# A windowed-attention and gated-FFN layer on eight cores: head outputs in groups of eight, small products on another engine, more PSUM banks before the first scores, and new slots

**Profile.** How to read it: one execution, slowest core, us unless ns; L and a number is a source line. 1 busy time by engine, 2 the same in 40 slices (tenths; PEclk the granted TensorE clock), 3 DMA queues, 4 the chain that set the end, 5 groups by cost and what they waited for, 6 DMA issues and landing times.

```text
span 765.5 us, 15975 instructions; the slowest of 8 cores (756.0 to 765.5 us)
## 1 busy us (share of the span) xinstructions
PE 624.0 (82%) x4680; PEld 325.0 (42%) x4680; DVE 561.7 (73%) x1241; ACT 538.3 (70%) x1060; POOL 194.8 (25%) x140
## 2 busy tenths in 40 slices
PE   1578789888898899999999998843699879797992
PEld 0234345444455444545555454421454334343441
DVE  3443388988988989898988888857548948849333
ACT  2125288879788889888988898743686586685773
POOL 4350111312321321332133213530102221301313
PEclk9998999999999999999999999985699999999997
DMA  7997286886668677687778777999953073070502
GB/s 184 172 178 128 41 156 97 166 139 133 140 122 153 125 135 150 130 165 140 153 130 165 136 154 126 144 160 181 214 159 133 33 238 120 13 237 27 191 19 94
DMA packets 201828, 104.93 MB, mean 137 GB/s; under 512 B 181008, under 2 KB 184208, under 8 KB 201744
## 3 DMA queue, kind: packets, MB, share of 16 engines
q1 hardware_dynamic: 194128, 89.23, 54.2%
q0 software_dynamic: 7616, 14.68, 12.3%
HBM read 56.70 MB, written 17.30 MB: 97 GB/s over the span
## 4 chain that ended last, share of the span: by engine, by line
PE 36%; DVE 18%; issue 12%; DVEq 9%; DMA 9%; ACT 8%; POOL 3%; ACTq 3%; SPq 1%; POOLq 0%
PE PS L438 16%; DMA PT<-Pn 5%; PE PS L454 5%; DVE sneg L632 4%; PE PS L571 4%; DVEq L702 3%; PE PS L542 3%; ACT Pn L802 3%; PE PS L583 2%; DVE tmpAB L613 2%; PE PS L473 2%; PE PS L431 2%; DVE tmpAB L610 2%; POOL kqnat L958 2%; DMA wbig<-wqkv 2%
## 5 line engine op out<-in xcount | busy, mean ns | idle before, releaser
L632 DVE CUSTOM_DVE_ANT_0 sneg<-PS,mqs 128x640 f32<-128x640 f32 (+1 forms) x272 | 219.3, 811 | 66.4 <-PE PS L454 60.1
L802 ACT ACTIVATE Pn<-sneg,nm 128x640 bf16<-128x640 f32 (+1 forms) x272 | 220.8, 813 | 31.5 <-DVE nm L632 20.4
L438 PE MATMUL PS<-wbig,xll 128*128 128x512 bf16 x768 | 184.3, 383 | 11.5 <-DVE tmpAB L613 11.4
L958 POOL TENSOR_TENSOR kqnat<-tmpAB 128x512 bf16<-128x512 f32 x74 | 94.0, 1272 | 328.0 <-DVE tmpAB L613 306.4
L454 PE MATMUL PS<-kT,qEO 128*128 128x128 bf16 (+3 forms) x656 | 116.1, 280 | 28.1 <-DVE nm L632 27.4
L438 PEld LDWEIGHTS PS<-wbig,xll 128*128 128x128 bf16 x768 | 69.4, 98 | 88.6 <-issue 18.8
L454 PEld LDWEIGHTS PS<-kT,qEO 128*128 128x128 bf16 x656 | 54.3, 99 | 78.3 <-issue 47.1
L473 PE MATMUL PS<-v_nat,PT 128*128 128x64 bf16 x1344 | 62.5, 195 | 20.7 <-DMA PT<-Pn 20.3
L542 PE MATMUL PS<-wout_b,oTs 128*128 128x512 bf16 x272 | 65.8, 385 | 3.6 <-ACT t L893 2.5
L473 PEld LDWEIGHTS PS<-v_nat,PT 128*128 128x128 bf16 x1344 | 52.8, 99 | 34.1 <-issue 24.5
L610 DVE TENSOR_TENSOR tmpAB<-PS,sb_tabs 128x512 f32<-128x512 f32 x74 | 50.8, 686 | 18.1 <-PE PS L438 17.6
(11 more groups left out here) (83 smaller groups left out, 922.7 us busy)
## 6 DMA issues: line engine op xcount, KB each, us to landing
xb<-x_ext SPq DMA_DIRECT2D x20, 512.0 KB, 4.6
x2spill<-xb SPq DMA_DIRECT2D x17, 512.0 KB, 3.2
wbig<-wqkv POOLq DMA_DIRECT2D x12, 512.0 KB, 22.1
kT<-x2spill SPq DMA_DIRECT2D x9, 512.0 KB, 5.6
out<-kT SPq DMA_DIRECT2D x9, 512.0 KB, 4.4
tmpAB<-x2spill SPq DMA_DIRECT2D x8, 512.0 KB, 6.3
v_nat<-x2spill SPq DMA_DIRECT2D x7, 512.0 KB, 8.1
out<-v_nat SPq DMA_DIRECT2D x7, 512.0 KB, 3.5
```

What stands on the lines that cost most here:

```text
L438: last = pe.matmul(PSf[:, col:col + 512], xlt_part(t, c * 128, 128), wslice(base, c, lo, 512), start=(c == 0), stop=(c == 7))
L632: ve.tensor_tensor_reduce(out=sneg[:, dst + lo:dst + 640], in0=PSf[:, col + lo:col + 640], in1=mqs[:, mcol + lo:mcol + 640], scale=-0.125, ...
L802: sc.activation(Pn[:, dst + lo:dst + 640], sneg[:, src + lo:src + 640], AF.Exp, bias=nm[:, hc:hc + 1], scale=-1.0, accum_out=rs[:, hc:hc + ...
L958: gp.tensor_tensor(dst[:, (i % 2) * 512:(i % 2) * 512 + 512], tmpA[:, toff:toff + 512], tmpB[:, toff:toff + 512], ALU.add).then_inc(S["nat ...
```

**Starting point.**

| what | before |
|---|---|
| time, median of 3 runs | 767.47 us (767.26 to 768.02) |
| the profiled execution: its time | 767.07 us |
| its span in the trace, slowest core | 765.5 us (cores 756.0 to 765.5 us) |
| TensorE matmul (PE) busy | 624.0 us, 82% |
| VectorE (DVE) busy | 561.7 us, 73% |
| ScalarE (ACT) busy | 538.3 us, 70% |
| GpSimd (POOL) busy | 194.8 us, 25% |

**Task.**

```python
def attn(x, w_qkv, w_out):
    q, k, v = split(x @ w_qkv, 3)              # 16 heads of 64
    q, k = rope(q), rope(k)
    scores = einsum('bhqd,bhkd->bhqk', q, k) / 8
    mask = (i >= j) & (i - j < 512)
    p = softmax(where(mask, scores, min))
    return einsum('bhqk,bhkd->bhqd', p, v) @ w_out

def ffn(x, W_r, W_k, W_v, mu_r, mu_k):
    xr = mu_r * x + (1 - mu_r) * x_prev        # x_prev: the row before
    xk = mu_k * x + (1 - mu_k) * x_prev
    r = sigmoid(xr @ W_r.T)
    return r * (square(relu(xk @ W_k.T)) @ W_v.T)

x = x + layernorm(attn(layernorm(x)))          # x: (4, 4096, 1024) f32
x = x + layernorm(ffn(layernorm(x)))
```

**Patch.**

- The heads' outputs are evicted eight at a time from a whole bank: two reciprocals and two evictions a tile in place of four of each.
- `-mean*rstd` of the second and the last normalisation is computed on GpSimd and no longer on VectorE.
- Products ahead of slot 56 go over all eight banks in turn, and the first scores and head outputs wait until these banks are free.
- The fifth input tile's load waits until K's weights have landed.
- Many slots move: loads, statistics and products of the start, the transposes (`PT_LAG` 0 to 3), the weighted sums and their eviction by one slot, and the slots around and within the feed-forward rounds, those of its weights among them.

```diff
-MM_SLOT = {"x": -2, "k0": 1, "k1": 2, "q0": 3, "kt": 6, "q1": 6, "v0": 8, "qt": 9, "v1": 10, "ot": 40,
+MM_SLOT = {"x": -2, "k0": 1, "k1": 2, "q0": 3, "kt": 5, "q1": 6, "v0": 8, "qt": 9, "v1": 10, "ot": 40,
            "w0": 44, "w1": 47}
-STEP_SLOT = {"xload": -23, "tabload": -20, "stats1": -9, "rstd1": -7, "norm1": -6, "stats2a": 45,
-             "stats2b": 48, "rstd2": 48, "nb2": 50, "apply2": 51, "add2": 53, "spill": 53}
+STEP_SLOT = {"xload": -17, "tabload": -20, "stats1": -8, "rstd1": -7, "norm1": -6, "stats2a": 46,
+             "stats2b": 48, "rstd2": 48, "nb2": 49, "apply2": 52, "add2": 53, "spill": 54}
 HEAD_SLOT = {
-    0: {"xload": -30, "tabload": -30, "stats1": -14, "rstd1": -12, "norm1": -12, "x": -10,
-        "k0": 34, "k1": 35, "kt": 38, "v0": 54, "v1": 61},
-    1: {"xload": -29, "tabload": -25, "stats1": -13, "rstd1": -10, "norm1": -10, "x": -8,
+    0: {"xload": -30, "tabload": -29, "stats1": -14, "rstd1": -13, "norm1": -13, "x": -11,
+        "k0": 31, "k1": 35, "kt": 38, "v0": 56, "v1": 60},
+    1: {"xload": -29, "tabload": -19, "stats1": -13, "rstd1": -12, "norm1": -10, "x": -8,
         "k0": 37, "k1": 38, "kt": 39, "v0": 62, "v1": 63},
-    2: {"xload": -28, "tabload": -24, "stats1": -8, "rstd1": -8, "norm1": -8, "x": -4,
+    2: {"xload": -27, "tabload": -23, "stats1": -8, "rstd1": -8, "norm1": -7, "x": -1,
         "k0": 39, "k1": 40, "kt": 42, "v0": 64, "v1": 66},
-    3: {"xload": -27, "tabload": -20, "stats1": -7, "rstd1": -5, "norm1": -4, "x": 1,
-        "k0": 42, "k1": 46, "kt": 49, "q0": 48, "q1": 49, "qt": 50, "v0": 67, "v1": 68},
+    3: {"xload": -25, "tabload": -21, "stats1": -4, "rstd1": -3, "norm1": -2, "x": 3,
+        "k0": 42, "k1": 46, "kt": 49, "q0": 48, "q1": 52, "qt": 53, "v0": 67, "v1": 68},
 }
 S_OFF = 12
 EX_LAG = 2
-PT_LAG = 0
-AV_LAG = 8
-OEV_LAG = 9
-
-
-
-F_OFF = 328
+PT_LAG = 3
+AV_LAG = 9
+OEV_LAG = 10
+
+
+
+F_OFF = 329
 UNITS = ([("fk", i) for i in range(8)] +
          [("fr", 0), ("fr", 1), ("fr", 2), ("fr", 3), ("fv", 0), ("fv", 1), ("fr", 4), ("fr", 5),
           ("fv", 2), ("fv", 3), ("fr", 6), ("fr", 7), ("fv", 4), ("fv", 5), ("fv", 6), ("fv", 7)])
-EARLY_SLOT = {"stats3": 54, "rstd3": 56, "norm3": 57, "tx": 59}
-MASK_OFF = -8
-PREP = 21
-ITEM_STEP = 1
-ITEM_SLOT = {"ld": -8, "stats3": -2, "rstd3": -1, "norm3": 0, "tx": 3}
-MIX0 = 313
+EARLY_SLOT = {"stats3": 54, "rstd3": 56, "norm3": 58, "tx": 60}
+MASK_OFF = -3
+PREP = 23
+ITEM_STEP = 2
+ITEM_SLOT = {"ld": -6, "stats3": -1, "rstd3": -1, "norm3": 1, "tx": 3}
+MIX0 = 312
 MIX0_STEP = 1
-MIX_LEAD = 11
-OUT_LAG = {"ff": 2, "rstd4": 2, "nb4": 3, "t2": 3, "ob": 6, "store": 14, "res": -5}
-WF_SLOT = {"wfk": 303, "wfr": 323, "wfv": 318}
+MIX_LEAD = 10
+OUT_LAG = {"ff": 2, "rstd4": 2, "nb4": 3, "t2": 3, "ob": 4, "store": 15, "res": -3}
+WF_SLOT = {"wfk": 298, "wfr": 314, "wfv": 317}
 FULL_SLOT = 332
+HEAD_END = 56
 N_FIRST = -30
...
     return AT.get((what, n))
+HEAD_USES = {}
+
+
 def mm_units():
     table, uses, count = {}, {}, 0
+    HEAD_USES.clear()
     for n in range(N_FIRST, N_LAST):
         for kind in list(MM_SLOT) + ["tx", "fk", "fr", "fv"]:
             t = tile_at(n, kind)
             if t is not None:
-                if n < FULL_SLOT:
+                if n < HEAD_END:
+                    bank = (6, 7, 0, 1, 2, 3, 4, 5)[count % 8]
+                    HEAD_USES[bank] = uses.get(bank, 0) + 1
+                elif n < FULL_SLOT:
                     bank = 6 + count % 2
                 else:
                     bank = (6, 7, 0, 1, 2, 3)[count % 6]
...
 def group_no(t, g):
-    return (t - QT0) * 4 + g
+    return (t - QT0) * 2 + g
 def rope_no(t, i):
...
             mqs = sb("mqs", [128, 3 * 640], BF16)
             nm = sb("nm", [128, 32], F32)
             rs = sb("rs", [128, 32], F32)
-            rl = sb("rl", [128, 8], F32)
+            rl = sb("rl", [128, 16], F32)
             st1 = sb("st1", [128, 32], F32)
             st2 = sb("st2", [128, 32], F32)
             st3 = sb("st3", [128, 32], F32)
...
                 bank, uses = MMI[(kind, t)][1:]
                 if uses > 0:
                     pe.wait_ge(S["free%d" % bank], uses)
-                elif bank < 4:
+                if bank < 4 and uses == HEAD_USES.get(bank, 0):
                     pe.wait_ge(S["mx"], NQ * 16)
+
+            def wait_head(pe, bank):
+
+                if HEAD_USES.get(bank, 0) > 0:
+                    pe.wait_ge(S["free%d" % bank], HEAD_USES[bank])
             def xsem(t):
                 return S[("x0", "x1", "x2r", "x3", "x4")[t % XR]]
...
                                 sync.wait_ge(spsem(t - XR), odd_even_cnt(t - XR, QT0))
                             if 0 <= t - XR - QT0 < 5:
                                 sync.wait_ge(S["xl2"], t - XR - QT0 + 1)
+                        if t == 4:
+                            sync.wait_ge(S["wk"], 64)
                         sync.dma_start(out=x_tile(t), in_=d_x[t * 128:(t + 1) * 128, :]).then_inc(xsem(t), 16)
                     if n == 44:
                         sync.wait_ge(S["wk"], 64)
...
                 if no >= 2:
                     pe.wait_ge(S["mx"], no - 1)
                 p, odd = divmod(h, 2)
+                if no < 2:
+                    wait_head(pe, 2 * odd)
+                    wait_head(pe, 2 * odd + 1)
                 qq = qO if odd else qE
                 qc = (t % 2) * 1024 + p * 128
                 for kb, col, nb in s_pieces(t, odd * 1024):
...
             def weighted(pe, t, p):
                 pr = pair_no(t, p)
-                g = p // 2
+                g = p // 4
                 first_kb = 1 if t == QT0 else 0
                 pe.wait_ge(ptsem(pr), 16 * (pr // PR + 1))
                 if p == 0:
                     pe.wait_ge(empty_sem("v1", t), empty_cnt("v1", t))
-                if p % 2 == 0 and group_no(t, g) >= 2:
+                if p % 4 == 0 and group_no(t, g) < 2:
+                    wait_head(pe, 4 + g)
+                if p % 4 == 0 and group_no(t, g) >= 2:
                     pe.wait_ge(S["oev"], group_no(t, g) - 1)
                 for odd in range(2):
                     h = 2 * p + odd
-                    col = 2048 + (g % 2) * 512 + (h % 4) * 64
+                    col = 2048 + g * 512 + (h % 8) * 64
                     for kb in range(first_kb, 5):
                         pc = (pr % PR) * 1280 + (odd * 5 + kb) * 128
                         vc = ((t - 4 + kb) % RV) * 1024 + h * 64
...
                     t = tile_at(n, "ot")
                     if t is not None:
                         wait_bank(pe, "ot", t)
-                        pe.wait_ge(S["oev"], group_no(t, 3) + 1)
+                        pe.wait_ge(S["oev"], group_no(t, 1) + 1)
                         transposes(pe, "ot", t, onat, 0)
                     for h, kind in enumerate(("w0", "w1")):
                         t = tile_at(n, kind)
...
                     if at is not None:
                         row_max(ve, *at)
                     at = head_at(n, OEV_LAG)
-                    if at is not None and at[1] % 4 == 3:
+                    if at is not None and at[1] % 8 == 7:
                         t, h = at
-                        g = h // 4
+                        g = h // 8
                         ve.wait_ge(S["av"], pair_no(t, h // 2) + 1)
-                        ve.reciprocal(rl[:, (g % 2) * 4:(g % 2) * 4 + 4],
-                                      rs[:, (t % 2) * 16 + 4 * g:(t % 2) * 16 + 4 * g + 4])
+                        ve.reciprocal(rl[:, g * 8:g * 8 + 8], rs[:, (t % 2) * 16 + 8 * g:(t % 2) * 16 + 8 * g + 8])
                         ve.drain()
                         if g == 0:
                             ve.wait_ge(S["mm"], mm_no("ot", t - 1) if t > QT0 else mm_no("v1", 2))
-                        ve.tensor_tensor(bass.AP(onat, g * 256, [[1024, 128], [64, 4], [1, 64]]),
-                                         bass.AP(PS, 2048 + (g % 2) * 512, [[4096, 128], [64, 4], [1, 64]]),
-                                         bass.AP(rl, (g % 2) * 4, [[8, 128], [1, 4], [0, 64]]),
+                        ve.tensor_tensor(bass.AP(onat, g * 512, [[1024, 128], [64, 8], [1, 64]]),
+                                         bass.AP(PS, 2048 + g * 512, [[4096, 128], [64, 8], [1, 64]]),
+                                         bass.AP(rl, g * 8, [[16, 128], [1, 8], [0, 64]]),
                                          ALU.mult).then_inc(S["oev"], 1)
                     for i, kind in ((0, "k0"), (1, "k1"), (2, "q0"), (3, "q1")):
                         t = tile_at(n, kind)
...
                         ve.bn_stats(stat(st2, t, 6, 6), t1[:, 512:1024])
                         ve.drain()
                         ve.bn_aggr(stat(st2, t, 12, 2), stat(st2, t, 0, 12)).then_inc(S["mv2"], 1)
-                    t = tile_at(n, "nb2")
-                    if t is not None:
-                        ve.wait_ge(S["rstd2"], t - QT0 + 1)
```

(19 more changed lines are left out.)

**After the run.** About level: a run takes 0.35% more time than it did.

The changed kernel takes 771.2 us (median, 769.47 to 781.19), the kernel before 768.1 us beside it; the ratio is 1.0035 with a 95% interval of 1.0024 to 1.0046. It is slower by 0.35%. In some executions of either kernel the cores of one die show a lower clock and a longer time (one of 781.19 us here); the medians have these in, the ratios and the means over executions leave them out. The profiled execution took 772.61 us; it has a span of 771.1 us on its slowest core, core 0, and of 748.7 us on its fastest.

The account below looks back on a forecast made before the run. No engine was taken to bound the attention alone, so time taken from VectorE would help only in part. 767.5 us less 8 (attention) and 4 (start) gave 755.5 us; predicted 756 us, range 742 to 770 us.

Parts of the forecast that it names:

- Loads that start earlier end earlier, but hit more transposes: End of the attention, where a transposing DMA takes 24.35 us on the chain while feed-forward weights load; counted as nothing.
- the feed-forward slots: Moved slots of the feed-forward part; the forecast counted no gain or loss for them.
- The attention: Some 17.7 us less VectorE time over 17 tiles; less than half counted, 8 us, as other engines are nearly as full.
- TensorE waits for VectorE to free the score banks: Attention, 130 to 490 us: TensorE in turn waits for VectorE, so time taken from VectorE helps, but not in full.
- VectorE's reciprocals, evictions and the idle time before them: Attention, 14 tiles: savings of 4.7 us on reciprocals, 5 us on evictions and 2.6 us of idle before evictions.
- the negated mean: Attention, 130 to 490 us, 14 tiles: its move takes 2.3 us from VectorE.
- The start: Before the attention: 4 us gained, 2 us from earlier K weights and 2 us added for the rest.
- K's weights: Start: TensorE waits 15.76 us for them; holding back the fifth input should bring them about 2 us earlier.
- the banks: Start: with eight banks products wait less for rotary evictions; other weights must still land, so 2 us added.
- The way to a slower time: End of attention: last transposes wait 12 us more, attention gives only 6 us, 773.5 us; slower by over 0.2%: chance 0.22.

**Why the prediction was wrong.**

W_k, W_r and W_v are the three feed-forward weights, loaded by GpSimd in four DMAs each; the handover is the stretch from the first load of W_k to the first feed-forward product.

- **The main cause.** The forecast was 756 us; the kernel took 771.2 us, and 768.1 us before. The loads of W_r and W_v went out sooner, 12 to 17 us behind W_k and not 21 to 28 us. With that they stood in front of a single DMA of 512 KB, SyncE's store of tile 16, for which VectorE must wait before it mixes: W_r on all cores, W_v too on the two that lost most. On the slowest core VectorE's wait grew from 8.1 to 26.4 us and the handover by 11.2 us, which ate the 9.3 us gained there up to the first load of W_k; the feed-forward rounds lost 3.8 us more. One added wait that holds these two loads until the store has landed takes the changed kernel from 771.2 to 763.0 us (0.9913 of the kernel before). The new slots of the loads alone, put into the kernel before, cost it 20 us (1.0266), and with the old slots put back into the changed kernel it took 768.6 us (0.9996).
- **The step that failed** was the forecast's "Loads that start earlier end earlier, but hit more transposes; I count nothing for it, nor for the feed-forward slots". The loads did end earlier, 51.2 us in place of 53.9 us behind the first of them on a mean core, but the handover cost 4.0 us on a mean core and 11.2 us on core 0, and the rounds 3.2 us (with their slots put back, 2.7 us of it returned). The forecast looked at one core only, but the metric is the slowest of eight: the handover lay between 58.0 and 63.7 us on all cores before, and between 56.2 and 72.9 us after.
- **The attention** came out near its forecast: 8 us forecast, 8.9 us measured up to the first feed-forward load. That TensorE waits for VectorE to free the score banks is in none of the rows that the forecast names for it, but the page of the kernel before has it, with 27.4 of the 28.1 us that TensorE is idle before the scores. VectorE's reciprocals, evictions and the idle time before them took (22.9 + 9.3 + 5.3) us for 216 heads before and (19.4 + 5.5 + 3.8) us for 224 after, 12.4 us less for the 272 heads of the kernel; the 164 ns of the negated mean, 2.8 us for 17 tiles, went to GpSimd. Which part of the change gave the 8.9 us was not separated, and the lags moved too. That the negated mean had a share is not borne out: with this product back on VectorE and the old slots of the loads, the stretch from the first row maximum to the first load of W_k took 407.7 us, and 408.0 us with the old slots alone.
- **The start** was forecast to give 4 us, 2 us of it from K's weights and 2 us from the banks, and gave none: the first row maximum came at 65.8 us and not at 65.2 us on a mean core. Holding back the fifth input gave K's weights less than the 2 us: the first K product started 17.2 us after the issue of the weight loads began, and 18.2 us before (on core 0 18.1 and 18.0 us). V's weights landed no sooner, 47.9 us after that issue and 47.4 us before. The chain of core 0 waits for them; their first product starts at 62.4 us, TensorE having stood 1.8 us for them (61.8 us before, without such a wait), so what the start gained ahead of them could not bring the scores forward:

```profile
21.74 40.04 DMA wbig<-wqkv
...
62.40 5.91 PE PS L453 x15
```

- **The way to a slower time** that the forecast named, weight loads closer together at the end of the attention, was the right place but not the right wait, so that its 773.5 us came near the measured 771.2 us was luck: TensorE's waits for transposes there fell from 19.0 to 9.9 us on a mean core; the wait that grew was VectorE's for the store, from 8.8 to 17.0 us. With the added wait, and nothing else altered, the gain of the attention does show.

**What to carry to other kernels.**

Before a bulk load is moved forward, list the single transfers that the running stage still has to make, and what waits for each; let the load wait for the one that an engine waits for in order, because a slot number doesn't hold it back when engines drift. Where independent cores share the metric, compare the spread of the cores and not one core: with the load slots put back and the product of the mean back on VectorE the mean core took 758.5 us in place of 764.4 us, and the kernel took 769.4 us against 770.7 us, which is not clear of the noise (0.9949 to 1.0013). A small product moved to another engine brings its wait into that engine's order, and can hold back a load that stands behind it (51 us behind the first load on one core, in place of 27 us).

**What the runs showed of the hardware.**

The transposing DMAs of SyncE suffer from the loads of GpSimd: their issue takes 1.35 us in the median and up to 15.8 us while weights load, and their landing 3.6 us in the median and up to 29.9 us (core 0 of the changed kernel). So does the store of tile 16: it landed in 3.2 to 3.5 us where no weight load was under way (the kernel before), in 6.0 to 7.3 us with W_k alone under way (the changed kernel with the other two loads held until the store has landed), and in 9.4 to 18.0 us with W_r or both others issued too (the changed kernel). The Trainium skill says in "DMA: Bandwidth & Descriptors", section "Issuing engines are not separate DMA queues", that transfers of all issuing engines run on the same 16 DMA engines and interleave; the trace agrees as far as it shows, with these landing times and a DMA share of 1.19 from 490 to 530 us on core 0 of the changed kernel.

Unexpected was that taking a long wait away made the kernel slower: with the first mixing seven slots later, VectorE's wait for the store was gone and the kernel took 785.0 us, 13.8 us more than with it. Why the store came late on some cores of an execution and in time on others was not traced further than to the transposing DMA in front of it.
